# A two-layer graph kernel: the s2 row goes through HBM instead of TensorE and ScalarE, and a tile's statistics move into the following step

## The chip, the cores and the metric

The kernel runs on one core of one Trainium2 chip. The metric is the device time of one execution in microseconds (us). A run of the kernel before took 548.68 us in the median of three (547.94 to 549.32).

The engines are named as the profile names them: PE is TensorE (PEld its weight loads), DVE is VectorE, ACT is ScalarE, POOL is GpSimd, and SP issues the DMAs.

## The reference

Eight graphs (batches) of 1,024 nodes with 256 features pass two layers; each layer is added to its input and normalised over the features.

```python
# layer 0: attention
h  = x @ W                                  # (8, 1024, 256)
s1, s2 = h @ a1, h @ a2                     # one number per node
e  = leaky_relu(s1[:, :, None] + s2[:, None, :], 0.2) * adj
att = softmax(e, axis=2)
x  = layernorm(x + elu(att @ h + beta * h))
# layer 1: graph convolution
norm_adj = adj * deg**-0.5 [:, None] * deg**-0.5 [None, :]
x  = layernorm(x + norm_adj @ (x @ weight) + bias)
```

For a tile of 128 nodes i, the scores need s1 as one number per partition and s2 as one row of 1,024 numbers that stands the same on all 128 partitions. That row, `s2b`, is what the change is about; so are the means and variances of the first layernorm.

## The kernel before, in words

A batch is eight tiles of 128 nodes. The program is written out by hand as one sequence of steps: step t of batch b works on many tiles at once, each in another stage. All five engines have their own list of instructions in this order and wait for each other by semaphores; no scheduler moves anything.

In step t of batch b, with n = 8b + t, the stages are these:

- three tiles ahead (n+3): ACT adds s1 to the row `s2b` (the "z" of L499, into `score`);
- two ahead (n+2): DVE does the leaky ReLU of `score` (L591, called "leaky" below) and multiplies it by the adjacency with a row maximum (L664, "mul"); POOL negates the maximum (L370);
- one ahead (n+1): ACT exponentiates (L454, "exp"), DVE takes the reciprocal of the row sum (L579) and adds beta on the diagonal (L582), PE transposes the result (L847), ACT and DVE split it in two parts (L484 `pt_hi`, L674 `pt_lo`);
- the tile itself: PE multiplies by h (`bank_att`, L732, in two halves), ACT and DVE form the elu (L474, L477, L599), POOL subtracts it from x (L376, which sets `r_done`), DVE takes the statistics (L685, `bn_stats`);
- one behind (n-1): DVE aggregates the statistics (`mv`, L620 in steps 4 to 7, L637 in steps 0 to 3); POOL makes of them the scale and the shift of the layernorm in four short instructions that wait for each other: add eps (L341), power -0.5 (L343), times mean (L345), negate (L348); ACT applies them (L489, "x1");
- two and three behind: POOL scales by the degree and splits (L330, L334), PE accumulates over the adjacency (`bank_acc`, L760).

Beside that, steps 0 to 3 make h of the next batch (x cast by DVE, L525, its rest by POOL, L315; PE; ACT L407; DVE L550 and L551, which writes s1 and s2 of a tile into `s12`). Steps 3 to 6 multiply the layer-1 sums of the batch before by its weight on PE, into `bank_mix`; one step later DVE adds that to x (L569, "residual"), takes its statistics (L615, L635), POOL makes scale and shift (L357, L359, L362, L365) and ACT applies them (L413).

The row `s2b` of the next batch is made in step 5: PE transposes four columns of `s12`, each widened to 128 columns, into `bank_mix` (`s2_rows`, L747); ACT copies the half row to `s2b` (L433); then the same for the second half. In step 5 the z of the next batch's first tile needs the whole row. `bank_mix` is one bank, so these eight transposes also stand between two products with the layer-1 weight: PE waits for the residual of the one (`r2_done`) and for the copies (`s2b_ready`).

SP's list per batch is: four loads of transposed x, four stores of results, four loads of x.

Of the kernel before, what the change touches and what calls it, by code (L numbers as in the profile page):

```python
# [31 lines left out]
F32 = mybir.dt.float32  # L32
# [21 lines left out]
def build(nc, x, xT, adj, adjT, W0, a, beta, W1, bias, out):  # L54
    with ExitStack() as ctx:
# [94 lines left out]
        s_ready, s2row_done, s2b_ready = sem("s_ready"), sem("s2row_done"), sem("s2b_ready")  # L150
        z_ready, leaky_done, max_done, negmax_done = (
# [69 lines left out]
        def _(sp):  # L221
# [17 lines left out]

            def round_(b, half_before, u):  # L240

                for c, q in ((b + 1, 2), (b + 1, 3), (b + 2, 0), (b + 2, 1)):
                    if batch_live(c):
                        load_xT(c, q)
                for q in range(PAIRS):
                    s = slot(1 - u, 2 * q)
                    if batch_live(b - 1):
                        sp.wait_ge(result_ready, (b - 1) * PAIRS + q + 3)
                        if last_pair(b - 1, q):
                            sp.wait_ge(last_result_ready, 1)  # L250
# [37 lines left out]
            load_xT(2, 1)  # L288
            sp.wait_ge(adjT_checked, T)
# [108 lines left out]
        def _(act):  # L398
# [30 lines left out]
            def copy_s2(b, i):  # L429
                if i == 0:  # L430
                    wait(act, z_ready, b * T)
                act.wait_ge(s2row_done, b * 2 + i + 1)
                nc.scalar.activation(s2b[:, i * HALF:(i + 1) * HALF], bank_mix[:, :], ACT.Copy).then_inc(s2b_ready, 1)  # L433
# [6 lines left out]
            def step(b, half, u, t):  # L440
# [26 lines left out]
                if batch_live(b + 1) and t == 5:  # L467
                    copy_s2(b + 1, 0)
# [10 lines left out]
                if batch_live(b + 1) and t == 5:  # L479
                    copy_s2(b + 1, 1)  # L480
# [10 lines left out]
                if live(b, t, 3):  # L491
                    tz = (t + 3) % T
                    par = u if t + 3 < T else 1 - u
                    if tz == 0:
                        act.wait_ge(s2b_ready, b * 2 + 4)
                    if isinstance(b, int) and n == -2:
                        act.wait_ge(w_split, 3)
                    wait(act, exp_done, n + 2)
                    nc.scalar.activation(score[:, (t + 3) % ZR, :], s2b[:, :], ACT.Identity,  # L499
                                         bias=s12[:, par, tz, 0:1]).then_inc(z_ready, 1)  # L500
# [10 lines left out]
        def _(dve):  # L511
# [90 lines left out]
            def step(b, half, u, t):  # L602
# [4 lines left out]
                if out_pair:  # L607
                    q = t - 4
                    residual(b - 1, 1 - u, q, out_bank(b, q))
                    if live(b, t, -1):  # L610
                        dve.wait_ge(stats_done, n)
                    for i in range(2):
                        s = slot(1 - u, 2 * q + i)
                        dve.wait_ge(r2_done, b * T - T + 2 * q + i + 1)
                        dve.bn_stats(o_stats[:, i, :], x1[:, s, :]).then_inc(ostats_done, 1)  # L615

                if live(b, t, -1) and t >= 4:
                    if not out_pair:
                        dve.wait_ge(stats_done, n)
                    dve.bn_aggr(mv[:, (t - 1) % SR, :], stats[:, (t - 1) % SR, :]).then_inc(mv_done, 1)  # L620
# [106 lines left out]
        def _(pe):  # L727
# [14 lines left out]
            def s2_rows(b, par, i):  # L742

                if i == 0:
                    pe.wait_ge(s_ready, b * T + T)
                for j in range(4):
                    mm = pe.transpose(bank_mix[:, j * P:(j + 1) * P],  # L747
                                      s12[:, par, 4 * i + j, 1:2].to_broadcast([P, P]), ident[:, :])
# [58 lines left out]
            def step(b, half, u, t):  # L807
# [18 lines left out]
                if batch_live(b + 1) and t == 5:  # L826
# [8 lines left out]
                if batch_live(b + 1) and t == 5:  # L835
                    pe.wait_ge(s2b_ready, b * 2 + 3)
                    s2_rows(b + 1, 1 - u, 1)
# [12 lines left out]
                if isinstance(b, int) and n == T - 2:  # L850
                    pe.wait_ge(rest_any_done, 1)
                    pe.wait_ge(s2b_ready, 4)
# [8 lines left out]
                if batch_live(b - 1) and 3 <= t < 7:  # L861
# [4 lines left out]
                    elif batch_live(b + 1) and t == 5:  # L866
                        pe.wait_ge(s2b_ready, b * 2 + 4)
# [40 lines left out]
```

## Time and profile before

| what | value |
|---|---|
| median of three runs | 548.68 us |
| profiled execution, its own time | 547.5 us |
| span of the profiled execution | 545.4 us |
| busy: PE, PEld | 486.6 us (89%), 444.2 us (81%) |
| busy: DVE, ACT, POOL | 467.0 us (86%), 415.1 us (76%), 444.2 us (81%) |
| time of one batch in the middle (copy of `s2b` to copy of `s2b`) | 60.4 us |

The span is what the trace covers; 2.1 us lie around it. A busy share counts the time in which an instruction of the engine ran, so an instruction that is held up while it runs counts as busy. Times in rows are us from the start of the span unless marked ns; the bracket at a row's end says how long the engine was idle before it and who released it.

### The profile page before, as it was taken

How to read it: one execution, taken by the hardware profiler on the slowest of the kernel's cores; microseconds unless marked ns; L12 is line 12 of the kernel's file. 1: busy time of each engine (PE TensorE's matmuls, PEld its weight loads, DVE VectorE, ACT ScalarE, POOL GpSimd, SP SyncE). 2: the span in 40 equal slices, each digit the busy share in tenths (PEclk: the TensorE clock that was granted, in tenths of full speed). 3: DMA queues.
4: the chain of work that ended last, by engine and by line, in shares of the span. 5: the costliest groups of instructions: out<-in, count | busy, mean ns of one | idle time of the engine just before them, and what ended most of it. 6: DMA issues, size and time to landing. Idle time of an engine off the chain costs nothing. (4 is left out here: it accounts for less than half of the span.)

```text
span 545.4 us, 10466 instructions
## 1 busy us (share of the span) xinstructions
PE 486.6 (89%) x3416; PEld 444.2 (81%) x3416; DVE 467.0 (86%) x1138; ACT 415.1 (76%) x771; POOL 444.2 (81%) x752
## 2 busy tenths in 40 slices
PE   3387698999999999999999999999999999889974
PEld 3276686898998899898989899889989899779954
DVE  4989987989889988989899988989898988998725
ACT  2548667788787978788887888787987878897642
POOL 0158999798899979997999889997989889978863
PEclk9758999999999999999999999999999999999988
DMA  6931220111013101310014100310103001200102
GB/s 226 385 123 65 78 78 19 61 40 39 22 40 118 38 20 40 128 46 23 20 39 137 30 31 22 135 40 20 41 36 121 1 20 40 98 2 19 40 22 77
DMA packets 16904, 35.18 MB, mean 64 GB/s; under 512 B 2000, under 2 KB 2128, under 8 KB 16848
## 3 DMA queue, kind: packets, MB, share of 16 engines
q1 hardware_dynamic: 16848, 34.48, 18.4%
q8 instruction: 29, 0.48, 0.4%
q14 instruction: 27, 0.22, 0.1%
HBM read 26.08 MB, written 8.39 MB: 63 GB/s over the span
## 5 line engine op out<-in xcount | busy, mean ns | idle before, releaser
L732 PE MATMUL bank_att<-h_hi,pt_hi 128*128 128x256 f32 x512 | 148.9, 291 | 9.8 <-DVE pt_lo L674 9.8
L732 PE MATMUL bank_att<-h_lo,pt_hi 128*128 128x256 f32 x512 | 145.5, 284 | 0.0
L732 PE MATMUL bank_att<-h_hi,pt_lo 128*128 128x256 f32 x512 | 145.4, 284 | 0.0
L732 PEld LDWEIGHTS bank_att<-h_hi,pt_hi 128*128 128x128 f32 x512 | 98.0, 191 | 20.4 <-issue 15.7
L732 PEld LDWEIGHTS bank_att<-h_lo,pt_hi 128*128 128x128 f32 x512 | 98.1, 192 | 0.1
L732 PEld LDWEIGHTS bank_att<-h_hi,pt_lo 128*128 128x128 f32 x512 | 98.0, 191 | 0.0
L760 PE MATMUL bank_acc<-adjT_hi,x1s_hi 128*128 128x512 f32 x256 | 78.8, 423 | 9.7 <-DVE gt_lo L558 6.0
L591 DVE SCALAR_TENSOR_TENSOR score<-score 128x1024 f32<-128x1024 f32 x64 | 85.5, 1336 | 1.8 <-ACT score L499 1.3
L674 DVE TENSOR_TENSOR pt_lo<-bank_pt,pt_hi 128x512 fp32r<-128x512 f32 x128 | 82.0, 680 | 1.3 <-ACT pt_hi L484 0.6
L847 PE MATMUL bank_pt<-ident,prob 128*128 128x128 f32 x512 | 68.6, 278 | 14.8 <-DVE prob L582 10.5
L474 ACT ACTIVATE elu<-bank_att,per_row 128x256 f32<-128x256 f32 x64 | 30.4, 475 | 67.0 <-PE bank_att L732 57.3
L664 DVE CUSTOM_DVE_ANT_0 score<-score,adj_sb 128x1024 f32<-128x1024 f32 x64 | 78.6, 1227 | 0.1
L454 ACT ACTIVATE prob<-score,per_row 128x1024 f32<-128x1024 f32 x64 | 73.2, 1143 | 2.0 <-POOL per_row L370 2.0
L499 ACT ACTIVATE score<-s2b,s 128x1024 f32<-128x1024 f32 x64 | 73.2, 1144 | 0.0
L847 PEld LDWEIGHTS bank_pt<-ident,prob 128*128 128x128 f32 x512 | 58.3, 143 | 17.0 <-DVE prob L582 17.0
L760 PE MATMUL bank_acc<-adjT_hi,x1s_lo 128*128 128x512 f32 x256 | 72.0, 398 | 0.0
L484 ACT ACTIVATE pt_hi<-bank_pt 128x512 fp32r<-128x512 f32 x128 | 68.6, 585 | 3.0 <-PE bank_pt L847 3.0
L334 POOL TENSOR_TENSOR x1s_lo<-elu,x1s_hi 128x256 fp32r<-128x256 f32 x64 | 53.0, 828 | 10.1 <-ACT x1s_hi L448 1.7
L330 POOL TENSOR_TENSOR elu<-x,dis 128x256 f32<-128x256 f32 x64 | 60.2, 940 | 0.1
L760 PEld LDWEIGHTS bank_acc<-adjT_hi,x1s_hi 128*128 128x128 f32 x256 | 43.6, 193 | 19.4 <-DVE gt_lo L558 9.1
L760 PEld LDWEIGHTS bank_acc<-adjT_hi,x1s_lo 128*128 128x128 f32 x256 | 48.4, 189 | 11.7
L343 POOL TENSOR_TENSOR per_row<-per_row,small 128x1 f32<-128x1 f32 x64 | 53.7, 839 | 5.0
(118 smaller groups left out, 1186.3 us busy)
## 6 DMA issues: line engine op xcount, KB each, us to landing
xT_sb<-xT_d SPq DMA_DIRECT2D x32, 256.0 KB, 2.7
x<-x_d SPq DMA_DIRECT2D x32, 256.0 KB, 3.6
out_d<-x SPq DMA_DIRECT2D x32, 256.0 KB, 2.0
adj_sb<-adj_d SPq DMA_DIRECT2D x8, 512.0 KB, 8.0
x<-adjT_d SPq DMA_DIRECT2D x8, 512.0 KB, 3.6
s2b<-W_d SPq DMA_DIRECT2D x1, 256.0 KB, 2.9
s2b<-a_d SPq DMA_DIRECT2D x1, 256.0 KB, 5.0
score<-W_d SPq DMA_DIRECT2D x1, 256.0 KB, 6.1
```

The costliest lines, as they stand in the source:

```text
L330: pool.tensor_tensor(elu[:, :], x1[:, s, :], dis[:, k:k + 1].to_broadcast([P, D]), ALU.mult).then_inc(x1s_done, 1)
L334: pool.tensor_tensor(x1s_lo[:, t % 2, :], elu[:, :], x1s_hi[:, t % 2, :].bitcast(F32), ALU.subtract).then_inc(x1s_split, 1)
L343: pool.tensor_tensor(rstd[:, one], var_eps[:, one], neg_half[:, 0:1], ALU.pow).then_inc(rstd_done, 1)
L454: nc.scalar.activation(prob[:, :], score[:, k % ZR, :], ACT.Exp, bias=neg_max[:, k:k + 1], accum_out=row_sum[:, k:k + 1]).then_inc(exp_don ...
L484: nc.scalar.activation(pt_hi[:, 4 * i:4 * i + 4, :], bank_pt[i][:, :].rearrange("p (k q) -> p k q", k=4), ACT.Copy).then_inc(pt_rounded, 1)
L499: nc.scalar.activation(score[:, (t + 3) % ZR, :], s2b[:, :], ACT.Identity, bias=s12[:, par, tz, 0:1]).then_inc(z_ready, 1)
L591: dve.scalar_tensor_tensor(out=score[:, k, :], in0=score[:, k, :], scalar=SLOPE, in1=score[:, k, :], op0=ALU.mult, op1=ALU.max).then_inc(l ...
L664: dve.tensor_tensor_reduce(out=score[:, k % ZR, :], in0=score[:, k % ZR, :], in1=adj_sb[:, m, :], scale=1.0, scalar=-3.4e38, op0=ALU.mult, ...
L674: dve.tensor_tensor(pt_lo[:, 4 * i:4 * i + 4, :], bank_pt[i][:, :].rearrange("p (k q) -> p k q", k=4), pt_hi[:, 4 * i:4 * i + 4, :].bitcas ...
L732: mm = pe.matmul(bank, lhs[l](p), rhs[r](p), start=first and j == 0, stop=last and j == len(passes) - 1, skip_group_check=skip)
L760: mm = pe.matmul(bank_acc[2 * i + c][:, :], l[:, par, c * P:(c + 1) * P], r[:, k, i * HALF:(i + 1) * HALF], start=first and k == 0, stop=l ...
L847: mm = pe.transpose(bank_pt[i][:, j * P:(j + 1) * P], prob[:, k * P:(k + 1) * P], ident[:, :])
```

## The change

It has two parts, and no arithmetic differs.

1. **The s2 row.** Batch 0's row is made as before. From batch 1 on, SP stores the eight columns of s2 from `s12` (128 partitions by 8 numbers) into a small HBM tensor `s2_rows_d`, waits for that store, waits until all z of the batch before are done (`z_ready`), and loads the row of 1,024 numbers from HBM onto all 128 partitions of `s2b`. The first z of the batch waits for that load (`s2b_in`). The eight transposes on PE and the two copies on ACT go, with their waits.
2. **The statistics.** `bn_stats` of a tile, the last instruction of DVE's step, moves into the following step: in steps 1 to 3 to its start, in step 0 behind the cast of the next batch's x, in steps 4 to 7 behind the residual.

```diff
@@ SP
+            def broadcast_s2(b):
+                sp.wait_ge(s_ready, (b + 1) * T)
+                sp.dma_start(s2_rows_d[b % 2].rearrange("m p -> p m"), s12[:, b % 2, :, 1],
+                             allow_slow_non_contiguous=True).then_inc(s2_stored, 16)
+                sp.wait_ge(s2_stored, b * 16)
+                sp.wait_ge(z_ready, b * T)
+                sp.dma_start(s2b[:, :], s2_rows_d[b % 2:b % 2 + 1].rearrange("o m p -> o (m p)").to_broadcast([P, N])
+                             ).then_inc(s2b_in, 16)
...
                     if batch_live(c):
                         load_xT(c, q)
+                if batch_live(b + 1):
+                    broadcast_s2(b + 1)
...
@@ ACT
-                if batch_live(b + 1) and t == 5:
-                    copy_s2(b + 1, 0)
+                if b == -1 and t == 5:
+                    copy_s2(0)
...
-                    if tz == 0:
-                        act.wait_ge(s2b_ready, b * 2 + 4)
+                    if tz == 0 and b == -1:
+                        act.wait_ge(s2b_ready, 2)
+                    elif tz == 0:
+                        act.wait_ge(s2b_in, (b + 1) * 16)
@@ DVE
                     residual(b - 1, 1 - u, q, out_bank(b, q))
-                    if live(b, t, -1):
-                        dve.wait_ge(stats_done, n)
+                if live(b, t, -1):
+                    k = (t - 1) % SR
+                    dve.wait_ge(r_done, n)
+                    dve.bn_stats(stats[:, k, :], x1[:, slot(u, t, -1), :]).then_inc(stats_done, 1)
+                if out_pair:
                     for i in range(2):
...
-                if live(b, t):
-                    k = t % SR
-                    dve.wait_ge(r_done, n + 1)
-                    dve.bn_stats(stats[:, k, :], x1[:, slot(u, t), :]).then_inc(stats_done, 1)
@@ PE
-                if batch_live(b + 1) and t == 5:
-
-                    if isinstance(b, int) and b < 0:
-                        pe.wait_ge(h_split, T)
-                    wait(pe, r2_done, b * T - T + 4)
-                    s2_rows(b + 1, 1 - u, 0)
+                if b == -1 and t == 5:
+
+                    pe.wait_ge(h_split, T)
+                    s2_rows(0)
...
-                    elif batch_live(b + 1) and t == 5:
-                        pe.wait_ge(s2b_ready, b * 2 + 4)
```

What this does to the lists is shown at three places. Line numbers of the kernel after are some 15 higher. First DVE, from the end of step 3 into step 4 of a middle batch, before:

```order
L674 TENSOR_TENSOR pt_lo<-bank_pt,pt_hi 128x512 [waits pt_rounded] x2
L685 BN_STATS stats<-x 128x6 [waits r_done]
L569 SCALAR_TENSOR_TENSOR x<-bank_mix,dis,x 128x256 [waits product_done,x1b_done]
L569 SCALAR_TENSOR_TENSOR x<-bank_mix,dis,x 128x256
L615 BN_STATS o_stats<-x 128x6 [waits r2_done,stats_done]
L615 BN_STATS o_stats<-x 128x6 [waits r2_done]
L620 BN_AGGR mv<-stats 128x2
```

The same place after:

```order
L691 TENSOR_TENSOR pt_lo<-bank_pt,pt_hi 128x512 [waits pt_rounded] x2
L584 SCALAR_TENSOR_TENSOR x<-bank_mix,dis,x 128x256 [waits product_done,x1b_done]
L584 SCALAR_TENSOR_TENSOR x<-bank_mix,dis,x 128x256
L628 BN_STATS stats<-x 128x6 [waits r_done]
L633 BN_STATS o_stats<-x 128x6 [waits r2_done] x2
L637 BN_AGGR mv<-stats 128x2 [waits stats_done]
```

The statistics have moved behind the two instructions of the residual, which wait for PE's product, and ahead of the aggregation.

Second DVE again, from the end of step 7 into step 0, after (before, the statistics stood between `pt_lo` and the cast):

```order
L691 TENSOR_TENSOR pt_lo<-bank_pt,pt_hi 128x512 [waits pt_rounded] x2
L540 CAST xs_hi<-xT_sb 128x512 [waits h_done,xT_in0]
L543 TENSOR_TENSOR xs_lo<-xT_sb,xs_hi 128x2x128 [waits x_rounded]
L628 BN_STATS stats<-x 128x6 [waits r_done]
L606 SCALAR_TENSOR_TENSOR score<-score 128x1024 [waits z_ready,stats_done]
```

The cast and the small subtraction of the next batch's x now come first. Third ACT in step 5 of a middle batch, before:

```order
L454 ACTIVATE prob,per_row<-score,per_row 128x1024 [waits negmax_done,pt_done]
L433 ACTIVATE s2b<-bank_mix 128x512 [waits s2row_done,z_ready]
L474 ACTIVATE elu<-bank_att,per_row 128x256 [waits x1s_split,r_done,att_done]
L477 ACTIVATE elu<-elu,small 128x256 [waits eu_done]
L433 ACTIVATE s2b<-bank_mix 128x512 [waits s2row_done]
L484 ACTIVATE pt_hi<-bank_pt 128x512 [waits pt_done] x2
L489 ACTIVATE x<-x,per_row 128x256 [waits shift_done]
L499 ACTIVATE score<-s2b,s 128x1024 [waits exp_done,s2b_ready]
```

And after:

```order
L467 ACTIVATE prob,per_row<-score,per_row 128x1024 [waits negmax_done,pt_done]
L487 ACTIVATE elu<-bank_att,per_row 128x256 [waits x1s_split,r_done,att_done]
L490 ACTIVATE elu<-elu,small 128x256 [waits eu_done]
L497 ACTIVATE pt_hi<-bank_pt 128x512 [waits pt_done] x2
L502 ACTIVATE x<-x,per_row 128x256 [waits shift_done]
L514 ACTIVATE score<-s2b,s 128x1024 [waits exp_done,s2b_in]
```

Both copies are gone, and the z waits for the load instead.

## Rows read from the trace of the kernel before

**Rows 1.** Stretch of one batch: length, busy PE, PEld, DVE, ACT, POOL, clock, DMA.
```profile
266.55:326.92 60.37, 58.34 (x427) 53.89 (x426) 54.34 (x138) 50.16 (x95) 53.38 (x93) 1.00 0.17 54
```

**Rows 2.** Timeline of POOL, steps 4 to 0 (batch 3), then batch 7: start, length.
```profile
259.07 0.19 POOL L341 TENSOR_TENSOR per_row<-mv,small 128x1 f32<-128x1 f32 x1 [1.20 <-DVE mv L620]
262.00 0.19 POOL L348 TENSOR_TENSOR per_row<-per_row,small 128x1 f32<-128x1 f32 x1
263.20 0.20 POOL L362 TENSOR_TENSOR o_per_row<-o_mv,o_per_row 128x2 f32<-128x2 f32 x1
266.88 1.60 POOL L343 TENSOR_TENSOR per_row<-per_row,small 128x1 f32<-128x1 f32 x1
269.53 0.19 POOL L348 TENSOR_TENSOR per_row<-per_row,small 128x1 f32<-128x1 f32 x1
274.48 0.55 POOL L343 TENSOR_TENSOR per_row<-per_row,small 128x1 f32<-128x1 f32 x1
276.22 0.19 POOL L348 TENSOR_TENSOR per_row<-per_row,small 128x1 f32<-128x1 f32 x1
283.20 0.19 POOL L348 TENSOR_TENSOR per_row<-per_row,small 128x1 f32<-128x1 f32 x1
284.43 0.67 POOL L362 TENSOR_TENSOR o_per_row<-o_mv,o_per_row 128x2 f32<-128x2 f32 x1
287.26 0.97 POOL L315 TENSOR_TENSOR xs_lo<-xT_sb,xs_hi 128x256 fp32r<-128x256 f32 x1 [0.37 <-DVE xs_hi L525]
...
504.44 1.60 POOL L343 TENSOR_TENSOR per_row<-per_row,small 128x1 f32<-128x1 f32 x1
512.12 0.55 POOL L343 TENSOR_TENSOR per_row<-per_row,small 128x1 f32<-128x1 f32 x1
```

**Rows 3.** Timeline of DVE, steps 4 to 6 of the same batch 3.
```profile
257.38 0.88 DVE L569 SCALAR_TENSOR_TENSOR x<-bank_mix,dis,x 128x256 f32<-128x256 f32 x2 [1.08 <-PE bank_mix L732]
...
264.54 0.43 DVE L685 BATCH_NORM_STATS2 stats<-x 128x6 f32<-128x256 f32 x1 [1.06 <-POOL x L376]
264.88 0.86 DVE L569 SCALAR_TENSOR_TENSOR x<-bank_mix,dis,x 128x256 f32<-128x256 f32 x2
...
266.86 1.21 DVE L591 SCALAR_TENSOR_TENSOR score<-score 128x1024 f32<-128x1024 f32 x1
...
274.87 1.22 DVE L591 SCALAR_TENSOR_TENSOR score<-score 128x1024 f32<-128x1024 f32 x1
...
276.41 0.48 DVE L599 SCALAR_TENSOR_TENSOR elu<-bank_att,per_row,elu 128x256 f32<-128x256 f32 x1
276.81 1.22 DVE L664 CUSTOM_DVE_ANT_0 score<-score,adj_sb 128x1024 f32<-128x1024 f32 x1
```

**Rows 4.** Timeline of ACT, steps 4 and 5 of batch 3, then batch 7.
```profile
262.23 0.60 ACT L489 ACTIVATE x<-x,per_row 128x256 f32<-128x256 f32 x1
262.74 1.14 ACT L499 ACTIVATE score<-s2b,s 128x1024 f32<-128x1024 f32 x1
...
266.55 0.60 ACT L433 ACTIVATE s2b<-bank_mix 128x512 f32<-128x512 f32 x1 [0.15 <-PE bank_mix L747]
...
270.26 0.61 ACT L489 ACTIVATE x<-x,per_row 128x256 f32<-128x256 f32 x1
270.75 1.16 ACT L499 ACTIVATE score<-s2b,s 128x1024 f32<-128x1024 f32 x1
...
507.32 0.60 ACT L489 ACTIVATE x<-x,per_row 128x256 f32<-128x256 f32 x1 [0.61 <-POOL per_row L348]
```

**Rows 5.** Timeline of PE in step 5 of batch 3: the first four of the eight transposes.
```profile
265.80 0.65 PE L747 MATMUL bank_mix<-ident,s 128*128 128x128 f32 x4
```

**Rows 6.** DMA issues: count, KB each, median us from issue to landing.
```profile
adj_sb<-adj_d SPq DMA_DIRECT2D x8, 512.0 KB, 8.0
x<-adjT_d SPq DMA_DIRECT2D x8, 512.0 KB, 3.6
beta_bc<-beta_d SPq DMA_DIRECT2D x1, 0.5 KB, 5.8
```

More of the change, by code:

```diff
@@ L54, in build @@
 def build(nc, x, xT, adj, adjT, W0, a, beta, W1, bias, out):
+    s2_rows_d = nc.dram_tensor("s2_rows_d", (2, T, P), F32).ap()
     with ExitStack() as ctx:
@@ L150, in build @@
         s_ready, s2row_done, s2b_ready = sem("s_ready"), sem("s2row_done"), sem("s2b_ready")
+        s2_stored, s2b_in = sem("s2_stored"), sem("s2b_in")
         z_ready, leaky_done, max_done, negmax_done = (
@@ L288, in _ @@
             load_xT(2, 1)
+            broadcast_s2(1)
             sp.wait_ge(adjT_checked, T)
@@ L427, in round_gt, with copy_s2 @@
                     nc.scalar.activation(gt_hi[:, i, c, :], bank_acc[2 * i + c][:, :], ACT.Copy).then_inc(gt_rounded, 1)
[L429 to L432, printed above, removed]
+            def copy_s2(i):
+                act.wait_ge(s2row_done, i + 1)
                 nc.scalar.activation(s2b[:, i * HALF:(i + 1) * HALF], bank_mix[:, :], ACT.Copy).then_inc(s2b_ready, 1)
@@ L478, in step @@
                                          bias=ones[:, :]).then_inc(em_done, 1)
-                if batch_live(b + 1) and t == 5:
-                    copy_s2(b + 1, 1)
+                if b == -1 and t == 5:
+                    copy_s2(1)
                 if live(b, t, 1):
@@ L617, in step @@
                 if live(b, t, -1) and t >= 4:
-                    if not out_pair:
-                        dve.wait_ge(stats_done, n)
+                    dve.wait_ge(stats_done, n)
                     dve.bn_aggr(mv[:, (t - 1) % SR, :], stats[:, (t - 1) % SR, :]).then_inc(mv_done, 1)
@@ L740, in make_h, with s2_rows @@
                         [lambda c, w=w: w[:, c, :] for w in (w0_hi, w0_lo)], range(C)).then_inc(h_done, 1)
-            def s2_rows(b, par, i):
+            def s2_rows(i):
                 if i == 0:
-                    pe.wait_ge(s_ready, b * T + T)
+                    pe.wait_ge(s_ready, T)
                 for j in range(4):
                     mm = pe.transpose(bank_mix[:, j * P:(j + 1) * P],
-                                      s12[:, par, 4 * i + j, 1:2].to_broadcast([P, P]), ident[:, :])
+                                      s12[:, 0, 4 * i + j, 1:2].to_broadcast([P, P]), ident[:, :])
                 mm.then_inc(s2row_done, 1)
@@ L825, in step @@
                     make_h(2 * t + 1, [xs_hi, xs_lo], bank_pt[1])
-                if batch_live(b + 1) and t == 5:
-                    if isinstance(b, int) and b < 0:
-                        pe.wait_ge(h_split, T)
-                    wait(pe, r2_done, b * T - T + 4)
-                    s2_rows(b + 1, 1 - u, 0)
+                if b == -1 and t == 5:
+                    pe.wait_ge(h_split, T)
+                    s2_rows(0)
                 if live(b, t):
@@ L834, in step @@
                     attend(u, 1).then_inc(att_done, 1)
-                if batch_live(b + 1) and t == 5:
-                    pe.wait_ge(s2b_ready, b * 2 + 3)
-                    s2_rows(b + 1, 1 - u, 1)
+                if b == -1 and t == 5:
+                    pe.wait_ge(s2b_ready, 1)
+                    s2_rows(1)
                 if live(b, t, 1):
@@ L851, in step @@
                     pe.wait_ge(rest_any_done, 1)
-                    pe.wait_ge(s2b_ready, 4)
+                    pe.wait_ge(s2b_ready, 2)
                     pe.matmul(bank_mix[0:1, 0:T], ones[:, :], rest_any[:, :], start=True,
```

## The prediction

> **What bounds the kernel now.** I read the busy time by engine over one middle batch first. PE is busy 58.34 of 60.37 us, DVE 54.34, POOL 53.38, ACT 50.16 [rows 1]. That looks like a kernel held by PE, and the change takes work off PE. But busy PE time is a sum over steps with different limits, so I followed the timelines of steps 4 to 0 in batch 3, looking on each engine for rows that name a releaser.
>
> POOL is the engine to look at. In step 4 it waits 1.20 us for DVE's aggregated statistics (`mv`); from that row at 259.07 to the row at 287.26 in the next step 0 no POOL row names a releaser; there it waits 0.37 us for the cast x [rows 2]. So over four of the eight steps POOL never waits for anyone. DVE does: 1.08 us for PE's product in step 4, 1.06 us for POOL's `r_done` in step 5 [rows 3]. The chain of a batch thus runs: PE's product at the end of step 3, DVE's residual and `mv` in step 4, POOL through steps 4 to 7 and on into the next batch. What shortens or lengthens it is what happens on POOL, ahead of `mv` in step 4, and at POOL's wait in step 0.
>
> POOL's four short instructions take unequal time. The power (L343) took 1.60 us in step 5 and 0.55 in step 6 [rows 2]. In step 5 DVE's leaky started at 266.86, 0.02 us before the power at 266.88, and POOL went on only when leaky, 1.21 us long, was over; in step 6 leaky started at 274.87, 0.39 after the power [rows 2, 3]. So whether leaky starts just before or just after the power decides about 1 us of POOL's step. The Trainium skill states such a rule in "SBUF — State Buffer", section "Who interferes with whom": VectorE with two SBUF inputs and GpSimd share a port that is an exclusive lock, and whoever issues first holds it while the other fully blocks. The step-5 rows agree (1.60 against 0.55); the step-6 rows agree only in part, since leaky at 274.87 fell into a power that ran to 275.03 and was not lengthened (1.22 against 1.21). By the rule in full leaky would have waited there; the sum below would be the same, since a power that is first goes through at 0.55 either way.
>
> **The change part by part.** The sum is made on the profiled execution, 547.5 us, which is 1.2 under the median of the runs.
>
> *Statistics, step 4.* They leave the wait for PE's product, 1.08 us long [rows 3], where they cost nothing, and stand behind the residual, ahead of `mv`, for which POOL waits. In DVE's queue they take 0.34 us (264.54 to the next start at 264.88 [rows 3]). Queued behind them are the result's statistics, `mv`, the reciprocal and leaky; POOL waits for `mv`. Cost: +0.34 a batch.
>
> *Statistics, step 0.* The cast of x comes ahead of them, so POOL's wait of 0.37 us for it [rows 2] goes: the cast is 0.34 us or more earlier, and POOL itself comes 0.34 later because of step 4. Gain: -0.37.
>
> *Statistics, steps 5 to 7.* DVE's wait of 1.06 us [rows 3] goes, but what DVE does with it, an earlier residual, ends at the reciprocal, which waits for ACT's exp, and POOL is not waiting. Nothing; the cover is POOL's own queue. In steps 1 to 3 the order is as before.
>
> *Transposes and copies.* PE loses eight transposes, 0.65 us for four [rows 5], so some 1.3 us and their waits; ACT loses two copies of 0.60 [rows 4]. Both work only in step 5. What they free is first seen at x1 (L489): in step 4 it starts at 262.23, 0.04 behind POOL's shift, which ended at 262.19; in step 5, behind the copies, at 270.26, 0.54 behind the shift at 269.72 [rows 2, 4]. Without copies x1 will wait for POOL. Batch 7 shows it: it has no next row to make, and there x1 in step 5 waits 0.61 us for POOL's shift [rows 4], and from the power of step 5 to that of step 6 it is 7.68 us, against 7.60 in batch 3 [rows 2]. So the work taken off frees no time on POOL.
>
> It does move leaky. From the end of the shift to the next leaky it is 4.67 us where x1 follows at once (262.19 to 266.86), to the next power 4.69 (266.88); one step later, where x1 is late, 5.15 to leaky (274.87) and 4.76 to the power (274.48) [rows 2, 3]. With x1 0.5 earlier, leaky of step 6 falls at 4.67 too, 0.09 ahead of the power, as now in step 5. So I expect the power of step 6 to be held, 1.6 us instead of 0.55, and by the same count that of step 7.
>
> The price: from shift to shift it is 7.53 us with the power held (262.19 to 269.72), and now 6.69 into step 6 (276.41) and 6.98 into step 7 (283.39) [rows 2]. Held steps cost 0.84 + 0.55 = 1.39; POOL gets back 0.47, since L362 then no longer meets mul (0.67 in step 7, 0.20 in step 4 [rows 2]). Lower bound +0.92. In steps 6 and 7 the elu stands ahead of mul, 0.40 us (276.41 to 276.81 [rows 3]), and what POOL has left may be held by mul that much longer, each time: upper bound +1.72. Nothing in the rows puts it at an end; I take the middle, +1.3.
>
> *Store and broadcast load.* SP has nothing else to issue between the last load of x (step 3) and the first result (end of step 4), so nothing is queued behind these two that would be late. The load may go when the last z of the batch ends (262.74 + 1.14 = 263.88) and must have landed at the next z, 270.75 now and about 270.3 after [rows 4]: 6.4 us. The nearest rows of 512 KB are 3.6 us for the loads of `adjT` and 8.0 for those of `adj`, which were issued close behind each other near the start [rows 6]. I take 3.6, since nothing else is in flight there: hidden, with more than 2 us to spare. At 8.0 it would be 1.6 us late each time, and 2 with the time to issue it. The store has 1,024 pieces of 4 bytes. The nearest row, 128 such pieces, landed in 5.8 us in the crowd at the start [rows 6]; eight times that is 46 us, the far end. The near end is the 3.6 us of a whole 512 KB [rows 6]. Between the last s2, written in step 3, and the last z, late in step 4, lies a step, some 7.5 us. I take the near end, since the 5.8 us were spent in a crowd: hidden.
>
> *Sum.* +0.34 - 0.37 + 1.3 = +1.27 a batch. It holds for batches 1 to 6, which have a row to make and steps 4 to 7 of this shape: 7.6 us. Batch 7 keeps +0.34; batch 0, where POOL also splits the adjacency, I put at nothing. Together +8.0: 547.5 + 8.0 = 555.5 us. With the two bounds, 6 x (0.89 to 1.69) + 0.34 gives 553 to 558. Against the median it would be 1.2 more; a measurement of this kernel tells about 0.3% (1.6 us) from no change.
>
> **The rivals.**
>
> *PE was the bound (faster).* If the chain runs through PE after all, the 1.3 us of transposes come off each of seven batches: 9 us, 538.5; half of it, 543. For it: 58.34 busy of 60.37. Against it: batch 7's POOL step, no shorter without them. It decides if POOL's step turns out shorter than 7.5 us once ACT and PE come earlier.
>
> *The powers stay ahead of leaky (no change).* The margin in step 6 is 0.09 us. If leaky comes 0.2 us later than I count, +0.34 - 0.37 is left, and the little that step 0 gains by a shorter meeting of L315 and DVE: 545.5 to 549.
>
> *The row comes late (slower).* If store or load takes some microseconds more than its cover, ACT's z in step 5 waits, with exp, normalise and POOL behind it. At 8.0 us for the load it is 2 us in each of seven batches: 561. The Trainium skill speaks against the store ("DMA: Bandwidth & Descriptors", section "Rules for kernel authors"): a strided last dimension becomes one descriptor per element, here 1,024. No row here shows such a store.
>
> **How the numbers follow.** Held powers 0.45; PE the bound 0.30; powers stay free 0.17, two thirds of it within 0.3% and most of the rest faster; late row 0.08. Faster by over 0.3%: 0.30 + 0.05 = 0.35; within 0.3%: 0.11; slower: 0.45 + 0.08 + 0.01 = 0.54. The likeliest gives 555.5. The range must take in most of the faster case and of the late row: 541 to 560 leaves out a tenth on either side. The likeliest one's own range is 553 to 558.
>
> **What would show it.** In the profile after: x1 of step 5 waits for POOL's shift; the powers (L343 now) of steps 6 and 7 last about 1.6 us, with leaky starting just ahead; `mv` of step 4 comes 0.34 us later behind the residual, POOL's wait for the cast of x in step 0 is gone; a batch takes some 61.6 us where it took 60.4; the load of `s2b` lands before ACT asks for it. I am wrong if the powers stay at 0.55, if a batch gets shorter than 60 us, or if ACT waits for the load.

## The result, and the profile after

| | before | after |
|---|---|---|
| median, us | 548.31 (546.88 to 549.32, 4 runs) | 566.6 (564.56 to 568.4, 4 runs) |
| ratio, 95% interval | | 1.0334 (1.0289 to 1.038) |
| span of the profiled execution, us | 545.4 | 563.9 |
| busy POOL, ACT, us | 444.2, 415.1 | 458.2, 409.4 |

The change makes the kernel 3.3% slower. The direction was forecast; the size was 18.3 us where 8.0 were forecast, outside the range. Here and below, a batch is measured on POOL from the power (L343 before, L358 after) of step 4 to that of the next batch's step 4; "6 to 7" is from the power of step 6 to that of step 7. The last column ends at the last power of batch 7; what follows it takes 21.3 us before and 21.2 after.

| us | before step 4 of batch 0 | batch 0 | 1 | 2 | 3 | 4 | 5 | 6 | rest of 7 |
|---|---|---|---|---|---|---|---|---|---|
| before | 77.99 | 60.59 | 60.38 | 60.38 | 60.37 | 60.40 | 60.38 | 56.40 | 27.20 |
| after | 78.52 | 61.60 | 63.95 | 62.48 | 63.77 | 62.41 | 63.79 | 58.90 | 27.28 |

Batches 1 to 5 carry 14.5 us of the 18.6 that these sums differ, batch 6 another 2.5. Batches alternate: +2.0 to 2.1 in 2 and 4, +3.4 to 3.6 in 1, 3 and 5.

POOL in batch 3 of the changed kernel, steps 4 to 0 (start, length, instruction, idle time before it and releaser):
```profile
266.28 0.19 POOL L356 TENSOR_TENSOR per_row<-mv,small 128x1 f32<-128x1 f32 x1 [1.54 <-DVE mv L637]
...
274.11 1.60 POOL L358 TENSOR_TENSOR per_row<-per_row,small 128x1 f32<-128x1 f32 x1
275.79 0.90 POOL L360 TENSOR_TENSOR per_row<-mv,per_row 128x1 f32<-128x1 f32 x1
...
281.64 1.60 POOL L358 TENSOR_TENSOR per_row<-per_row,small 128x1 f32<-128x1 f32 x1
283.32 1.29 POOL L360 TENSOR_TENSOR per_row<-mv,per_row 128x1 f32<-128x1 f32 x1
...
289.56 1.60 POOL L358 TENSOR_TENSOR per_row<-per_row,small 128x1 f32<-128x1 f32 x1
...
296.02 1.70 POOL L330 TENSOR_TENSOR xs_lo<-xT_sb,xs_hi 128x256 fp32r<-128x256 f32 x1
```
The powers of steps 6 and 7 (281.64, 289.56) now last 1.60 us, where 0.55 stood in [rows 2]; all of batches 2 to 6 are so. The product behind the power in step 6 lasts 1.29 us. In step 0 the wait for the cast is gone, but POOL's part of x, 0.97 us in [rows 2], lasts 1.70.

DVE beside it:
```profile
264.26 0.88 DVE L584 SCALAR_TENSOR_TENSOR x<-bank_mix,dis,x 128x256 f32<-128x256 f32 x2 [1.42 <-PE bank_mix L745]
265.05 0.42 DVE L628 BATCH_NORM_STATS2 stats<-x 128x6 f32<-128x256 f32 x1
...
266.03 0.17 DVE L637 BATCH_NORM_AGGREGATE mv<-stats 128x2 f32<-128x6 f32 x1
...
281.62 1.21 DVE L606 SCALAR_TENSOR_TENSOR score<-score 128x1024 f32<-128x1024 f32 x1
...
283.35 1.21 DVE L681 CUSTOM_DVE_ANT_0 score<-score,adj_sb 128x1024 f32<-128x1024 f32 x1
...
295.87 1.27 DVE L606 SCALAR_TENSOR_TENSOR score<-score 128x1024 f32<-128x1024 f32 x1
```
Leaky starts 0.02 us ahead of the power of step 6 (281.62 and 281.64), where it started 0.39 behind ([rows 2, 3]); mul starts 0.03 behind the start of the product (283.35 and 283.32), and leaky of step 0 stands 0.15 ahead of POOL's part of x (295.87 and 296.02). In each pair POOL gets on only when the DVE instruction is over, also in the pair of mul and the product, where POOL was first by 0.03 us.

ACT, step 5 of batch 3, and what is waited for in the whole span (us in total, times, longest):
```profile
276.99 0.60 ACT L502 ACTIVATE x<-x,per_row 128x256 f32<-128x256 f32 x1 [0.94 <-POOL per_row L363]
```
```profile
PE bank_pt L745 <- POOL xs_lo L330: 10.8, 5, 2.2
ACT score L514 <- DMA s2b<-s_rows_d: 2.3, 1, 2.3
```
```profile
s2b<-s_rows_d SPq DMA_DIRECT2D x7, 512.0 KB, 4.2
```
x1 waits for POOL, as forecast. ACT waits for the row once only; the load takes 4.2 us from issue to landing. New is that PE waits some 2.15 us for POOL's part of x, held in step 0 at the start of each of batches 2 to 6.

Two batches of the changed kernel (length, busy PE, PEld, DVE, ACT, POOL, clock, DMA share, GB/s), against [rows 1]:
```profile
266.55:330.32 63.77, 59.32 (x418) 54.73 (x418) 54.00 (x139) 49.36 (x92) 56.00 (x93) 0.97 0.19 59
330.32:392.73 62.41, 57.68 (x418) 53.15 (x418) 53.98 (x139) 49.37 (x92) 55.46 (x93) 1.00 0.19 60
```
ACT is busy less, POOL 2 to 2.6 us more with the same work.

The longer of the two kinds of batch loses its time in step 1 of the batch that follows (2, 4 and 6): 8.22 to 8.26 us to step 2, where it is 7.18 in batch 3. POOL's part of x in step 1, with mul beside it in the first case, in batch 2 and then in batch 3:
```profile
182.34 1.22 DVE L681 CUSTOM_DVE_ANT_0 score<-score,adj_sb 128x1024 f32<-128x1024 f32 x1
```
```profile
182.44 2.28 POOL L330 TENSOR_TENSOR xs_lo<-xT_sb,xs_hi 128x512 fp32r<-128x512 f32 x1 [0.59 <-DVE xs_hi L540]
...
246.18 1.31 POOL L330 TENSOR_TENSOR xs_lo<-xT_sb,xs_hi 128x512 fp32r<-128x512 f32 x1
```
In batches 2, 4 and 6 POOL waits some 0.6 us for the cast and then starts 0.10 us behind mul, which holds it for 0.97 more.

### The profile page after: what moved, and what is told of

The parts are those of the page before. It is cut to its first block and busy times, and to the rows that moved or that the text cites. A ratio compares the mean times of both kernels' runs of the same rounds, so it can differ in the third digit from the quotient of the medians.

```text
span 563.9 us, 10320 instructions
## 1 busy us (share of the span) xinstructions
PE 483.3 (86%) x3360; PEld 440.1 (78%) x3360; DVE 464.3 (82%) x1138; ACT 409.4 (73%) x757; POOL 458.2 (81%) x752
## 2 busy tenths in 40 slices
DMA packets 25191, 38.87 MB, mean 69 GB/s; under 512 B 9392, under 2 KB 9520, under 8 KB 25136
## 5 line engine op out<-in xcount | busy, mean ns | idle before, releaser
L858 PE MATMUL bank_pt<-ident,prob 128*128 128x128 f32 x512 | 70.6, 283 | 28.4 <-DVE prob L597 22.9
L606 DVE SCALAR_TENSOR_TENSOR score<-score 128x1024 f32<-128x1024 f32 x64 | 83.1, 1299 | 4.0 <-ACT score L514 3.0
L358 POOL TENSOR_TENSOR per_row<-per_row,small 128x1 f32<-128x1 f32 x64 | 67.5, 1055 | 5.0
L349 POOL TENSOR_TENSOR x1s_lo<-elu,x1s_hi 128x256 fp32r<-128x256 f32 x64 | 54.3, 848 | 10.9 <-ACT x1s_hi L461 3.6
L502 ACT ACTIVATE x<-x,per_row 128x256 f32<-128x256 f32 x64 | 38.4, 599 | 29.1 <-POOL per_row L363 28.7
L360 POOL TENSOR_TENSOR per_row<-mv,per_row 128x1 f32<-128x1 f32 x64 | 53.4, 834 | 5.0
```

Source lines behind the costliest of these rows:

```text
L349: pool.tensor_tensor(x1s_lo[:, t % 2, :], elu[:, :], x1s_hi[:, t % 2, :].bitcast(F32), ALU.subtract).then_inc(x1s_split, 1)
L358: pool.tensor_tensor(rstd[:, one], var_eps[:, one], neg_half[:, 0:1], ALU.pow).then_inc(rstd_done, 1)
L360: pool.tensor_tensor(mean_rstd[:, one], mv[:, k, 0:1], rstd[:, one], ALU.mult).then_inc(mean_rstd_done, 1)
L606: dve.scalar_tensor_tensor(out=score[:, k, :], in0=score[:, k, :], scalar=SLOPE, in1=score[:, k, :], op0=ALU.mult, op1=ALU.max).then_inc(l ...
L858: mm = pe.transpose(bank_pt[i][:, j * P:(j + 1) * P], prob[:, k * P:(k + 1) * P], ident[:, :])
```

## The experiments

The theories at the start: A, leaky standing ahead of POOL's power holds POOL, and this is the loss; B, what was not forecast comes from the moved statistics; C, the row comes late. Ratios are to the kernel before, with a 95% interval.

| run | us | ratio |
|---|---|---|
| s2_only | 562.78 | 1.0267 (1.0233 to 1.03) |
| stats_only | 562.87 | 1.0281 (1.0249 to 1.0313) |
| leaky_behind | 569.37 | 1.0398 (1.0367 to 1.0429) |
| act_late | 568.11 | 1.0381 (1.0351 to 1.0411) |
| s2_late | 561.29 | 1.0252 (1.0221 to 1.0282) |
| stats_ahead | 548.33 | 1.0007 (0.9991 to 1.0022) |
| x_s2 | 593.94 | 1.0837 (1.0815 to 1.0859) |
| x_before | 588.37 | 1.0747 (1.072 to 1.0773) |
| dma_added | 550.36 | 1.0052 (1.0035 to 1.0069) |
| s2_later | 558.57 | 1.0198 (1.017 to 1.0226) |
| x_early | 548.35 | 1.0006 (0.999 to 1.0022) |
| x_early_s2 | 554.52 | 1.013 (1.0109 to 1.0151) |
| om_after | 560.08 | 1.0223 (1.0197 to 1.0249) |
| lock_before | 545.09 | 0.9961 (0.9947 to 0.9975) |
| lock_after | 548.85 | 1.0035 (1.0006 to 1.0063) |
| lock_s2 | 549.16 | 1.0033 (1.001 to 1.0055) |
| placed_before | 546.47 | 0.9983 (0.9966 to 1.0001) |
| placed_after | 542.47 | 0.9899 (0.9879 to 0.9919) |

**Each half alone.** s2_only takes the statistics back to the end of their step; stats_only is the kernel before with the statistics moved.

> The change without the move of the statistics: the row by store and load as in the changed kernel, the statistics of a tile at the end of its own step as before. Theory A (VectorE's leaky holds POOL, because x1 and the scores are no longer late on ScalarE): the loss stays, 560 to 566 us, with the powers of steps 6 and 7 at 1.6 us and leaky 0.02 us before them; only the 0.35 us of step 4 comes back (6 batches, some 2 us). Theory B (what was not forecast comes from the moved statistics): 553 to 557 us, the forecast sum without its term for the statistics. Theory C (the row comes late, ScalarE waits for the load): 560 to 566 us, but with score waiting for s2b in most batches.

> The move of the statistics alone, the row spread by TensorE and ScalarE as before. Theory A: 546 to 552 us (0.34 us in step 4 lost, 0.37 us in step 0 won, the powers of steps 6 and 7 still 0.55 us). Theory B: 555 to 560 us. Theory C: 547 to 551 us.

Each half alone costs some 15.5 us, both together 18.3. In s2_only batches 1 to 5 take 62.03 to 62.29, and the whole loss of some 1.7 us lies in 6 to 7 (7.93 against 7.10) and 7 to 0 (10.23 against 9.32). stats_only took longer than either theory expected: the powers of its steps 6 and 7 are long too.
```profile
274.30 0.19 POOL L348 TENSOR_TENSOR per_row<-per_row,small 128x1 f32<-128x1 f32 x1
...
279.19 1.60 POOL L343 TENSOR_TENSOR per_row<-per_row,small 128x1 f32<-128x1 f32 x1
```
```profile
274.53 0.60 ACT L489 ACTIVATE x<-x,per_row 128x256 f32<-128x256 f32 x1
```
```profile
276.64 0.88 DVE L569 SCALAR_TENSOR_TENSOR x<-bank_mix,dis,x 128x256 f32<-128x256 f32 x2 [0.87 <-PE bank_mix L730]
277.43 0.42 DVE L613 BATCH_NORM_STATS2 stats<-x 128x6 f32<-128x256 f32 x1
...
279.17 1.21 DVE L591 SCALAR_TENSOR_TENSOR score<-score 128x1024 f32<-128x1024 f32 x1
```
The reader is to see x1 of step 5 at 274.53, 0.04 behind the end of the shift (274.49), where it stood 0.54 behind ([rows 2, 4]) although both copies are there. So leaky comes at 279.17, 0.02 ahead of the power. Two things took that lateness away. The statistics put POOL 0.34 us later in step 4. And in step 5 the residual no longer stands behind them: before, PE's transposes waited for it (0.37 us from the start of the last product ahead of them, 265.43, to theirs, 265.80), and now they follow at once (269.85 and 269.97), 0.25 us sooner, and ACT's copies can go sooner too. No run separates the two; with the 0.34 alone x1 would stand some 0.2 us behind the shift and leaky, 4.6 us behind x1, some 0.1 behind the power (an estimate from these rows). There was one margin, and either half uses it up; that is why the halves don't add.

In s2_only the first row was late by 3.42 us. SP's issues, then ACT's row:
```profile
76.99 0.43 SPq L245 DMA_DIRECT2D s_rows_d<-s  x1
87.42 0.34 SPq L249 DMA_DIRECT2D s2b<-s_rows_d  x1
```
```profile
93.15 1.15 ACT L514 ACTIVATE score<-s2b,s 128x1024 f32<-128x1024 f32 x1 [3.42 <-DMA s2b<-s_rows_d]
```
The load went when the store had landed, 10.4 us after its issue and close behind the loads of the start; the last z of batch 0, for which it must wait too, was over at 81.94. Batch 0 was 4.0 us longer for it and what follows.

**The statistics ahead of the residual.** In stats_ahead they move into the following step as in the change, but first:

```diff
+                if live(b, t, -1):
+                    ... dve.bn_stats(stats[:, k, :], ...).then_inc(stats_done, 1)
                 if out_pair:
                     residual(b - 1, 1 - u, q, out_bank(b, q))
-                if live(b, t, -1):
-                    ... dve.bn_stats(stats[:, k, :], ...).then_inc(stats_done, 1)
```


> The statistics moved into the following step as in the change, but ahead of the residual of steps 4 to 7 instead of behind it; the row by TensorE and ScalarE as before. Theory A (what the move costs is that the statistics, and with them the power, come behind a residual that waits for TensorE, so that the power meets leaky): 545 to 549 us, powers of steps 6 and 7 at 0.55 us. Rival B (the statistics in the following step cost whatever stands around them): 558 to 564 us.

No difference to before, batches of 60.33 to 60.41 us, powers of steps 6 and 7 at 0.55. What the move costs is the place behind a residual that waits for PE, not the move.

The run also tests the gain that was forecast for step 0, since there its statistics stand behind the cast as in the change. Nothing came: POOL still waits 0.36 us for the cast in step 0 of batches 1 to 6, and the cast, 0.60 us long in the kernel before, now starts beside POOL's addition of the bias (287.34 and 287.33) and takes 1.01 us.

**The transfers alone.** dma_added keeps transposes and copies (into a buffer nobody reads) and lets the scores read the loaded row.

> The kernel before with the store and the load added and nothing taken away: the scores read the row that the load brings, TensorE's eight transposes of step 5 and ScalarE's two copies still run, the copies into a free buffer; statistics in their old place. If the transfers cost nothing but the first row (ScalarE waited 3.4 us for it once in the run without the transposes): 547 to 552 us, powers of steps 6 and 7 at 0.55 us. If the transfers cost each batch something: 556 us or more.

```profile
278.65 0.55 POOL L358 TENSOR_TENSOR per_row<-per_row,small 128x1 f32<-128x1 f32 x1
...
285.75 0.55 POOL L358 TENSOR_TENSOR per_row<-per_row,small 128x1 f32<-128x1 f32 x1
```
Batches 1 to 6 are those of before to 0.03 us; batch 0 is 3.9 longer, and ACT waits 3.2 us for the first row. So C holds once, not in each batch, and the rest of the loss of s2_only comes from what was taken away, not from what was put in its place.

**ACT made late again.** act_late (on the changed kernel) and s2_late (on s2_only) put two ScalarE copies back into step 5, s2_later three:

```diff
+                elif batch_live(b + 1) and t == 5:
+                    nc.scalar.activation(xs_hi[:, :, :], w1_hi[:, :, :].bitcast(F32), ACT.Copy)
```


> The changed kernel with two ScalarE copies of 512 elements (about 0.6 us each) put back into step 5 where the copies of s2 stood, from a constant into a buffer that is free then. Theory A: x1 is late again by a good microsecond in step 5, leaky starts 0.2 to 0.4 us after the powers of steps 6 and 7, which take 0.55 us: 553 to 561 us, faster than the changed kernel although ScalarE does more. Theories B and C: 566 to 569 us or slower.

> The row by store and load and the statistics in their old place, with two ScalarE copies of 512 elements put back into step 5 (from a constant into a free buffer; TensorE's eight transposes stay gone). Theory A, now narrower (the powers of steps 6 and 7 are free only while leaky starts 0.3 us behind them; either half of the change moves the two together): the copies make x1, the scores and so leaky of steps 6 and 7 late again, the powers take 0.55 us, 546 to 551 us, some 12 us faster than the kernel without the copies. Theory C (the store, the load or their wait cost the time): no gain, 561 to 565 us.

> The row by store and load, statistics in their old place, and three ScalarE copies of some 0.62 us in step 5: one ahead of elu, two behind it. With two copies x1 came 0.03 us after shift, no later than without them; the third puts it some 0.55 us after, as before the change (0.54 us). If the lateness of x1 on ScalarE is what keeps leaky behind the powers: powers of steps 6 and 7 back at 0.55 us and 548 to 553 us. If it isn't: 561 to 564 us.

The first two gained 1.5 us or nothing (561.29 against 562.78; 568.11 against 566.6), and neither made x1 late: in s2_late the copies filled ACT's waits (0.77 us for `bank_att` in s2_only, 0.24 with the copies), and in act_late x1 of step 5 still waits 0.41 us for the shift. s2_late, the shift and x1 of step 5:
```profile
275.09 0.19 POOL L363 TENSOR_TENSOR per_row<-per_row,small 128x1 f32<-128x1 f32 x1
```
```profile
275.31 0.60 ACT L506 ACTIVATE x<-x,per_row 128x256 f32<-128x256 f32 x1
```
So neither is a test of A. With the third copy x1 came 0.38 us behind the shift's end, and the power of step 6 went back to 0.55 us in batches 2 to 6, that of step 7 to 1.41; batches took 61.6 us, 4.2 us less than s2_only in all with more work on ACT, but short of the 10 or more expected:
```profile
279.57 0.55 POOL L358 TENSOR_TENSOR per_row<-per_row,small 128x1 f32<-128x1 f32 x1
...
281.69 1.71 POOL L374 TENSOR_TENSOR o_per_row<-o_per_row,small 128x2 f32<-128x2 f32 x1
```
The second line shows why it was short: mul, now at 281.63, holds the power of the output statistics instead.

**Leaky put behind the power.** leaky_behind:

```diff
+                if live(b, t, -1) and t >= 4:
+                    dve.wait_ge(rstd_done, n)
                 if live(b, t, 2):
                     leaky_of(b, t)
```


> The changed kernel, but in steps 4 to 7 VectorE's leaky waits for POOL's power of the step. Theory A: the powers of steps 4 to 7 fall from 1.60 to 0.55 us; the mean times rstd after it is then held 1.3 instead of 0.9 us, so a step gains some 0.6 us where VectorE has the room for the wait: 548 to 560 us. Theories B and C: nothing to gain from the powers, and leaky 0.8 us later: 566 to 575 us.

The powers of steps 4 to 7 took 0.55 us and the kernel got slower, against A as stated:
```profile
277.28 0.55 POOL L358 TENSOR_TENSOR per_row<-per_row,small 128x1 f32<-128x1 f32 x1
277.91 1.23 POOL L360 TENSOR_TENSOR per_row<-mv,per_row 128x1 f32<-128x1 f32 x1
279.22 1.25 POOL L363 TENSOR_TENSOR per_row<-per_row,small 128x1 f32<-128x1 f32 x1
```
Leaky (277.86, 1.23 us) holds the product, mul (279.20, 1.22 us) the negation. The long power is not the loss itself. Theory A was changed to: leaky and mul each hold whatever POOL would start while they run, and a step of POOL is its own work plus these two holds. om_after tests it with a delay of 0.16 us in which DVE does useful work:

```diff
-                if live(b, t, 2):
-                    leaky_of(b, t)
                 if out_pair:
                     for i in range(2):
                         dve.bn_aggr(o_mv[:, i, :], o_stats[:, i, :]).then_inc(omv_done, 1)
+                if live(b, t, 2):
+                    leaky_of(b, t)
```


> The changed kernel with the two aggregations of the output statistics (0.16 us together) ahead of leaky in steps 4 to 7 instead of behind it, so that leaky starts some 0.15 us behind POOL's power instead of 0.02 us ahead. If the long power is itself the loss (1.05 us in each of four steps): 545 to 556 us. If leaky and mul hold whatever POOL would start beside them: powers at 0.55 us, but the product behind the power longer (some 0.9 to 1.3 us), a step about 7.3 to 7.7 us, 560 to 569 us.

Powers at 0.55 us (1.54 in step 7), a step of 7.4 to 7.5 us, 560.08: as the theory of holds says. The product took 0.75 us and the negation 1.24:
```profile
273.77 0.75 POOL L360 TENSOR_TENSOR per_row<-mv,per_row 128x1 f32<-128x1 f32 x1
274.60 1.24 POOL L363 TENSOR_TENSOR per_row<-per_row,small 128x1 f32<-128x1 f32 x1
```

**POOL given less work.** x_before and x_s2 let DVE form x1 times dis (0.62 us on POOL), behind `mv`; x_early and x_early_s2 do so right behind the statistics, with `mv` behind that.

> The kernel before with the same relief of POOL. If POOL is the chain: 533 to 544 us, above the run with the row by store and load as long as TensorE is near its bound of 58.3 us a batch. If it isn't: 546 to 552 us.

> The row by store and load, the statistics in their old place, and POOL relieved: the product of x1 with dis (128x256, 0.62 us and the gap behind it, 64 times) is made by VectorE ahead of the scaling of prob. If POOL is the chain through every step, up to 0.7 us a step comes back until TensorE with some 57.6 us a batch bounds it: 530 to 548 us. If TensorE's or VectorE's own chain bounds it: 556 to 563 us.

> The kernel before, the statistics of a tile and their mean and variance first in the following step, and the product of x1 with dis made by VectorE right behind the statistics instead of by POOL (0.62 us and its gap in each step). If POOL's 7.1 to 7.5 us of steps 4 to 7 are the bound and VectorE has the 0.35 us: 536 to 545 us. If VectorE's product holds POOL up as in the run where it stood late (588 us): 560 us or more.

> The same with the row by store and load: 534 to 545 us if POOL is relieved; TensorE's transposes and ScalarE's copies are gone here, so this should be the faster of the two by up to 1 us a batch, unless leaky meets a power again as in the changed kernel (then 550 us or more).

x_before and x_s2 came out far above every time expected. In x_before POOL waits for that product in nearly every step:
```profile
278.65 0.74 POOL L327 TENSOR_TENSOR x1s_lo<-elu,x1s_hi 128x256 fp32r<-128x256 f32 x1 [1.83 <-DVE elu L575]
```
x_early cut POOL's busy time by some 3.6 us a batch (53.3 to 49.8) and left the time as it was, with batches of 60.97 to 61.01 us. But DVE got the work, 54.3 to 56.9 us busy, and POOL now waits for ACT and DVE. So less load on POOL at DVE's cost gains nothing; what relief of POOL alone would give, and which wait bounds x_early, wasn't settled. x_early_s2 keeps the powers of steps 4 to 7 at 0.55 us in batches 1 to 6; of its 6.2 us over x_early 4.8 lie in batch 0, with the late first row.

**Leaky and mul placed inside POOL's powers.** In steps 4 to 7 of batches 1 to 6, over all runs, a power that had run for 0.05 us or more when leaky started lasted 0.55 us in nearly every row and 0.71 at most, and the second power 0.70 or 0.71 when mul started inside it. So each is made to start just inside a power. In steps 4 to 7 of the lock runs leaky waits for the sum under the power and one aggregation, mul (with elu ahead of it) for the sum under the second power:

```diff
+                if out_pair and live(b, t, 2):
+                    dve.wait_ge(ve_done, n)
+                if out_pair:
+                    dve.bn_aggr(o_mv[:, 0, :], ...).then_inc(omv_done, 1)
                 if live(b, t, 2):
                     leaky_of(b, t)
...
+                    if out_pair:
+                        dve.wait_ge(ove_done, b * PAIRS - PAIRS + t - 3)
                     dve.tensor_tensor_reduce(out=score[:, k % ZR, :], ...
```


> The kernel before; in steps 4 to 7 leaky waits for the sum under POOL's power and one small aggregation, and mul, with elu ahead of it, waits for the sum under POOL's second power, so that each starts just inside a power, which goes on beside it. If each holds what POOL would start next, the hold is 0.6 us at leaky and 0.4 us at mul instead of 1.75 us together (steps 4 and 5) and 1.3 us (steps 6 and 7); a step then takes POOL some 6.8 us and TensorE's 7.2 us bounds it: 536 to 545 us. If VectorE's waits cost more than they give: 550 us or more.

> The same placing with the row by store and load and the statistics in their old place. By the theory of holds 538 to 548 us, 3 us of it the first row, which comes late once. By the rival: 557 us or more.

> The same placing in the changed kernel. By the theory of holds all four steps fall from 7.5 to 7.9 us to about 7 us and the time to 540 to 552 us, most of the loss back although both halves of the change stay. By the rival (the long powers are a companion of the loss, which is elsewhere): 560 us or more.

lock_after has both halves of the change and is 17.7 us faster than the changed kernel. The placing alone is worth 2 to 3 us (lock_before, batches of 60.1 us); with it on both sides, 3.8 us are left of the 18.3 that the change cost. So most of the loss was the place of two DVE instructions. lock_before lies at the upper end of what was expected, lock_s2 1.2 us above it (batches 1 to 5 of 59.2 to 61.7). In lock_after batches 3 to 5 took 59.2 us, shorter than before; 1 and 2 took 61.1 and 62.0, and mul there started 0.04 to 0.05 us ahead of the second power in steps 5 to 7:
```profile
214.48 1.74 POOL L374 TENSOR_TENSOR o_per_row<-o_per_row,small 128x2 f32<-128x2 f32 x1
```
```profile
214.43 1.22 DVE L686 CUSTOM_DVE_ANT_0 score<-score,adj_sb 128x1024 f32<-128x1024 f32 x1
```
placed_after puts the small negation of 1/sum between that wait and mul, and spreads the row of batch 1 as before; placed_before has the placing without the change.

> lock_after with two more edits: the small negation of 1/sum moves between the wait for the sum under the second power and mul, so that mul starts some 0.1 us later and behind the power in every batch; and the row of batch 1 is still spread by TensorE and ScalarE, by store and load only from batch 2 on, so that no batch waits for the first row. By the theory of holds 59.2 us in every batch from 1 on and some 61 in batch 0: 538 to 543 us, faster than both kernels. If the slow batches have another cause: 546 to 550 us.

> The kernel before with the same placing of leaky and mul, neither half of the change in it. If the change is worth something once the collisions are gone (TensorE's transposes 0.65 us and ScalarE's copies 1.2 us a batch): 543 to 546 us, 0.5 to 0.9 us a batch more than placed_after. If it is worth nothing: within 1 us of placed_after.

```profile
265.57 0.55 POOL L357 TENSOR_TENSOR per_row<-per_row,small 128x1 f32<-128x1 f32 x1
266.19 0.74 POOL L359 TENSOR_TENSOR per_row<-mv,per_row 128x1 f32<-128x1 f32 x1
...
267.43 0.70 POOL L373 TENSOR_TENSOR o_per_row<-o_per_row,small 128x2 f32<-128x2 f32 x1
268.21 0.70 POOL L376 TENSOR_TENSOR o_per_row<-o_mv,o_per_row 128x2 f32<-128x2 f32 x1
```
```profile
265.69 1.19 DVE L607 SCALAR_TENSOR_TENSOR score<-score 128x1024 f32<-128x1024 f32 x1
...
267.65 1.21 DVE L692 CUSTOM_DVE_ANT_0 score<-score,adj_sb 128x1024 f32<-128x1024 f32 x1
```
```profile
258.62:317.89 59.27, 57.29 (x418) 53.01 (x418) 54.39 (x139) 48.98 (x92) 51.46 (x92) 1.00 0.20 63
```
In steps 4 to 7 of batches 1 to 6 leaky starts 0.06 to 0.13 us and mul 0.08 to 0.44 us inside a power, and no power is lengthened; batches 1 to 5 take 59.25 to 59.28 us, and 542.47 us is 1% below the kernel before. placed_before takes 60.13 a batch. So with leaky and mul placed, the work taken off PE and ACT, with the statistics moved, is worth 0.86 us a batch: 4.0 us (0.7%) between the medians. The placing also moves elu ahead of mul in steps 4 and 5; that was not tried alone.

The theory of holds in numbers. A hold is the length of the held instruction less its length when free (power 0.55, second power 0.70, the others 0.19); the rows are those above, [rows 2], and two more of before:
```profile
275.10 1.04 POOL L345 TENSOR_TENSOR per_row<-mv,per_row 128x1 f32<-128x1 f32 x1
...
277.45 0.63 POOL L362 TENSOR_TENSOR o_per_row<-o_mv,o_per_row 128x2 f32<-128x2 f32 x1
```

| step, power to power | us | held by leaky | held by mul | us less holds |
|---|---|---|---|---|
| before, 6 to 7 | 7.10 | 0.85 (product) | 0.44 (L362) | 5.81 |
| after, 5 to 6 | 7.53 | 1.05 (power) | 0.71 (product) | 5.77 |
| after, 6 to 7 | 7.92 | 1.05 (power) | 1.10 (product) | 5.77 |
| leaky_behind, 5 to 6 | 7.86 | 1.04 (product) | 1.06 (negation) | 5.76 |
| om_after, 5 to 6 | 7.38 | 0.56 (product) | 1.05 (negation) | 5.77 |
| placed_after, 5 to 6 | 7.03 | 0.55 (product) | 0.51 (L376) | 5.82, after a wait of 0.15 |

That the last column hardly moves says that POOL waited for nothing else in these steps. That leaky and mul are what lengthens its rows is shown by the runs that moved them: s2_later, om_after, lock_after.

## Why the prediction was wrong in size

- *POOL is the chain of steps 4 to 7.* It held in the changed kernel: no POOL row of steps 5 to 7 names a releaser, and a step is its work plus the holds. That the work taken off PE and ACT frees no time on POOL holds too, as long as leaky and mul hold it; once they are placed, that work is worth 0.86 us a batch.
- *Statistics in step 4, +0.34.* Measured: `mv` behind the residual, 3 to 4 longer by 0.34 (7.20 against 6.86). Right as a price. But the step counted only this price. The move also sets POOL back against ACT and lets the residual of step 5 come sooner, and together these make leaky meet the powers without the other half of the change (stats_only): 15.5 us.
- *Statistics in step 0, -0.37.* This step failed. POOL's wait is gone and 7 to 0 is 0.34 shorter than in s2_only (9.89 against 10.23), but POOL's part of x then starts behind leaky instead of ahead of it, lasts 1.70 us for 0.97, PE waits some 2 us for it, and 0 to 1 is 0.4 longer (7.56 against 7.15): nothing is left. Nor was it there without a held power: in stats_ahead the wait stays at 0.36 us. In three batches step 1 to 2 takes a further 1.1 us (8.25 against 7.16), POOL's wait for the cast and the hold by mul shown above, which no term foresaw. stats_only has such batches too, s2_only has none, so it comes with the moved statistics; how the two kinds come to alternate stays open.
- *Transposes and copies free nothing, x1 becomes bound by POOL, leaky falls just ahead of the power.* Right: leaky is 0.02 us ahead, forecast at 0.09, and the powers take 1.6 us.
- *The price of held steps, +1.3 (0.92 to 1.72).* Mis-sized: 1.7 in s2_only (0.83 in 6 to 7, 0.9 in 7 to 0), the upper bound. The middle was taken because no row seemed to decide. With elu ahead of mul, mul falls upon the product, 1.10 us of hold; L362 does give back what was counted (0.20 us in step 6, where it was 0.63), but more than twice of that is paid at the product.
- *Store and load hidden.* Right for six rows, wrong for the first: dma_added waits 3.2 us once. At the start the store took 10.4 us, where the near end, 3.6, was taken for all seven. The Trainium skill ("DMA: Bandwidth & Descriptors", section "Rules for kernel authors") has a strided last dimension lowered to one descriptor per element; the page of the profile agrees, 9,392 packets under 512 bytes against 2,000 before, 1,056 more for each of the seven stores.
- *Sum.* Forecast +1.27 for batches 1 to 6. Measured +2.0 to 2.1 in batches 2 and 4, which is 0.42 for the price and 0.4 for step 0 above the sum; +3.4 to 3.6 in 1, 3 and 5; +2.5 in batch 6; +1.5 up to the end of batch 0, which was put at nothing. Of the 10.6 us by which the sums of the table exceed the forecast, some 4 lie in the three long steps 1, some 5 in the price and step 0, and 1.5 before the end of batch 0.
- *Rivals.* PE was not the bound of the changed kernel, busy 59.32 of 63.77 us and 57.68 of 62.41; at 57.29 of 59.27 in placed_after it is near it. The late row came once.

## What to carry to other kernels

Where VectorE's long instructions with two SBUF inputs run beside a busy GpSimd, add up what each holds: a GpSimd step here is its own work plus the holds, and a start moved by 0.2 us was worth 1 us (the second power of lock_after, 1.74 us with mul 0.05 ahead, 0.70 with mul 0.16 behind its start). Before taking work off an engine that seems to wait anyway, ask which order its lateness keeps; and if a gain is lost to such a meeting, fix the meeting with a wait on the other engine's progress rather than give up the change. Two edits that each use up the same margin don't add, so run them apart.

## What was not expected of the hardware

A power that has run for 0.05 us or more lets leaky or mul start beside it, and neither is held (placed_after: leaky 1.19 us, 0.12 behind the start of a power of 0.55), while a power that begins 0.02 to 0.05 us behind the DVE instruction does its work only when that is over. Being first by the trace is not always enough: the product, 0.03 us ahead of mul (283.32 and 283.35), was held for 1.10 us. The Trainium skill ("SBUF — State Buffer", section "Who interferes with whom") has the pair of ports held for the whole instruction by whoever starts first. The rows where DVE is first agree. So does POOL's part of x of the kernel before, 0.97 us long, which is first by 0.29 us and stretches leaky to 1.76 us (287.26 and 287.55). Where the power is first, DVE does not wait for its end, against that rule as stated.
